# Attention rows in descending order, with the next group's K and V projections beside the short rows

## The diff under test

The rows of a group go from 15 down to 0, and row i's scores stand beside the transposes of row i + 1. The K and V projections of the next group no longer stand in one stretch: they are put, by a table, beside rows 11 to 0, four tiles at a time, each chunk of four once the current group's keys and values of those columns are no longer read. Row 15 of the next group is scored in the tail of this one, beside what is left of rows 1 and 0. For each head the probabilities of a row are packed to i + 1 tiles, which leaves the ends of both buffers free for staging. In the last group the second layernorm, its transposes and the FFN weights' transposes are spread over rows 9 to 0; the FFN goes from the last chunk of rows to the first, its first two gate and up products stand within the tail of attention, and its loop has them two steps ahead of the down products in place of one. The arithmetic is the same. Steps named here: `kr` is the root of the K norm (formerly part of `kn`), `split` cuts the weights in high and low parts, `finish` issues the last products of a row, `end` the normalising of one head on POOL.

```diff
--- before.py
+++ after.py
...
+def place(i):
+    return NT - 1 - i
...
+    steps += [("q_scale", top), ("kT", 3), ("q", top - 1), ("q_square", top - 1)]
+    for h in range(GH):
+        steps += [("score", top, h, b) for b in range(len(score_blocks(top)))]
+        steps += beside_row(top, h, True)
+        if h == 0:
+            steps.append(("v", 3))
+    return steps
...
+def beside_row(i, h, more):
+    one, two = (i - 1) % NT, (i - 2) % NT
     steps = []
+    if h == 1 and (more or i >= 2):
+        steps.append(("q", two))
+    if h == 0 and (more or i >= 1):
+        steps += [("q_sums", one), ("qT", one)]
+    steps.append(("end", i, h))
+    if h == 0 and (more or i >= 1):
+        steps.append(("q_scale", one))
+    if h == 1 and (more or i >= 2):
+        steps.append(("q_square", two))
+    return steps
+def next_head():
+    return {(14, 1): [("split", 2)], (12, 1): [("split", 0)],
+            (11, 0): [("kv", 12)], (11, 2): [("kv", 13)], (10, 0): [("kv", 14)], (10, 2): [("kv", 15)],
+            (9, 0): [("kr", 3)], (9, 2): [("kn", 3)], (8, 1): [("kT", 3)], (7, 0): [("v", 3)],
+            (7, 1): [("kv", 8)], (7, 2): [("kv", 9)], (6, 0): [("kv", 10)], (6, 2): [("kv", 11), ("kr", 2)],
+            (5, 1): [("kn", 2)], (5, 2): [("kT", 2)], (4, 0): [("v", 2)], (4, 1): [("kv", 4)], (4, 2): [("kv", 5)],
+            (3, 0): [("kv", 6)], (3, 2): [("kv", 7), ("kr", 1)], (2, 1): [("split", 1)], (2, 2): [("kn", 1)], (1, 0): [("kT", 1)],
+            (1, 1): [("v", 1), ("kv", 0)], (1, 2): [("kv", 1), ("kv", 2)], (0, 0): [("kv", 3), ("kr", 0)], (0, 2): [("kn", 0)]}
+def second_layernorm():
+    def norm(*tiles):
+        return [("norm", t) for t in tiles]
+    return {(14, 1): [("split", 2)],
+            (9, 1): [("stats", 12, 16), ("root", 12, 16)], (7, 0): [("pads",)],
+            (6, 0): norm(15, 14), (6, 1): [("nT", 7)], (6, 2): norm(13, 12), (6, 3): [("nT", 6)],
+            (5, 0): [("stats", 8, 12), ("root", 8, 12)], (5, 1): [("ffw", 2)], (5, 2): [("ffw", 5)] + norm(11, 10), (5, 3): [("nT", 5)],
+            (4, 0): norm(9, 8), (4, 1): [("nT", 4)], (4, 3): [("ffw", 8)],
+            (3, 1): [("ffw", 0)], (3, 3): [("ffw", 1)],
+            (2, 2): [("stats", 4, 8), ("root", 4, 8)],
+            (1, 0): [("ffw", 6)] + norm(7, 6), (1, 1): [("ffw", 7)], (1, 2): [("nT", 3)] + norm(5, 4), (1, 3): [("ffw", 3)],
+            (0, 0): [("nT", 2)], (0, 1): [("ffw", 4)]}
...
+    for i in range(NT - 2, -1, -1):
+        above = i + 1
         for h in range(GH):
-            scores = [("score", i, h, b) for b in range(len(score_blocks(i)))] if i < NT else []
-            tiles = quarter(i, h)
-            steps += scores
-            if i == NT and h == 0:
-                steps.append(("inv",))
-                if last:
-                    steps += [("norm", t) for t in range(4)]
-            if i >= 2 and 0 in tiles:
-                finish(i - 2)
-            if i == NT and h == 0:
-                steps += beside(-1)
+            steps += [("score", i, h, b) for b in range(len(score_blocks(i)))]
+            tiles = quarter(above + 1, h)
+            if i <= NT - 3 and 0 in tiles:
+                finish(i + 2)
             for j in tiles:
-                steps.append(("pT", i - 1, j))
+                steps.append(("pT", above, j))
                 if j >= 1 and projections:
                     steps.append(("wo", projections.pop()))
-                products.append((i - 1, j))
+                products.append((above, j))
                 if len(products) > LAG:
                     steps.append(("pv",) + products.pop(0))
-                if i == NT:
-                    steps += beside(j)
-            if h == 1 and i < NT - 2:
-                steps.append(("q", i + 2))
-            if h == sums_head and i < NT - 1:
-                steps.append(("q_sums", i + 1))
-            if h == 0 and i < NT - 1:
-                steps.append(("qT", i + 1))
-            if i < NT:
-                steps.append(("end", i, h))
-            if h == sums_head and i < NT - 1:
-                steps.append(("q_scale", i + 1))
-            if h == 1 and i < NT - 2:
-                steps.append(("q_square", i + 2))
-            if (i, h) == (NT - 1, 3) and not last:
-                steps.append(("split", 0))
-            if (i, h) == (0, 2):
-                steps.append(("split", 2))
-            if last and h == 3 and i < NT and i % 4 == 1 and i > 4:
-                steps += [("stats", i - 5, i - 1), ("root", i - 5, i - 1)]
-    finish(NT - 1)
+            steps += beside_row(i, h, not last) + beside.get((i, h), [])
     if last:
-        steps += [("ffw", n) for n in (3, 4, 5)]
-        steps += [("wo", NT - 1), ("stats", NT - 1, NT), ("root", NT - 1, NT), ("norm", NT - 1)]
-        return steps + [("gate_up", 0, 0), ("nT", 7)]
-    return steps + [("kT", 3), ("qT", 0), ("v", 3), ("wo", NT - 1)]
+        steps += [("inv",)]
+        finish(1)
+        steps += [("pT", 0, 0), ("gate_up", 0, 0), ("wo", projections.pop()), ("pv", 0, 0), ("outT", 0)]
+        steps += [("stats", 1, 4), ("root", 1, 4), ("gate_up", 0, 1), ("wo", 0), ("stats", 0, 1), ("root", 0, 1)]
+        steps += [("norm", t) for t in (3, 2, 1)] + [("ff", 0, 0), ("norm", 0), ("nT", 1), ("nT", 0)]
+        return steps
+    top = NT - 1
+    steps.append(("kT", 0))
+    for h in range(GH):
+        steps += [("score", top, h, b) for b in (3, 2, 1, 0)]
+        if h == 0:
+            finish(1)
+        if h == 1:
+            steps += [("pT", 0, 0), ("wo", projections.pop())]
+        if h == 2:
+            steps += [("pv", 0, 0), ("outT", 0)]
+        steps += beside_row(top, h, True)
+        if h == 2:
+            steps += [("v", 0)]
+    return steps + [("wo", 0)]
...
-        rows = even[:, 0:NT * HID].rearrange("p (t c) -> p t c", c=HID)
-        kv_rows = rows
-        rest = even[:, NT * HID:]
-        squares = rest[:, 0:NT * D].rearrange("p (t d) -> p t d", d=D)
-        gate_raw = rest[:, 0:MT * HID].rearrange("p (m c) -> p m c", c=HID)
-        up_raw = rest[:, MT * HID:2 * MT * HID].rearrange("p (m c) -> p m c", c=HID)
+        first_rows = even[:, 0:NT * HID].rearrange("p (t c) -> p t c", c=HID)
+        last_rows = even[:, 7 * GH * P:7 * GH * P + NT * HID].rearrange("p (t c) -> p t c", c=HID)
+        staged = odd[:, 12 * GH * P:16 * GH * P].rearrange("p (t c) -> p t c", c=HID)
+        raw = odd[:, 8 * GH * P:8 * GH * P + 2 * MT * HID]
+        gate_raw = raw[:, 0:MT * HID].rearrange("p (m c) -> p m c", c=HID)
+        up_raw = raw[:, MT * HID:2 * MT * HID].rearrange("p (m c) -> p m c", c=HID)
+        def prob(i, h, a, b):
+            at = h * (i + 1) * P
+            return (even, odd)[i % 2][:, at + a:at + b]
+        def norm_rows(part):
+            return last_rows if part is final else first_rows
+        def kv_rows(part, t):
+            return first_rows[:, t, :] if part is first else staged[:, t % 8, :]
+        def kv_chunk(part, c):
+            return first_rows[:, 4 * c:4 * c + 4, :] if part is first else staged[:, 4 * (c % 2):4 * (c % 2) + 4, :]
         down_raw = w_raw[:, 0:CT * IPAD].rearrange("p (r i) -> p r i", i=IPAD)
-        ffw = [(kT_hi, kT_lo), (v_hi, v_lo), (w_hi, w_lo)]
+        ffw = [(kT_hi[:, BANK:], kT_lo[:, BANK:]), (v_hi[:, 4 * D:], v_lo[:, 4 * D:]), (w_hi[:, :], w_lo[:, :])]
...
-                        nc.scalar.activation(squares[:, t, :], bank[:, 0:D], ACT.Square, accum_out=k_ssq[:, t:t + 1])
-                        nc.scalar.activation(kv_rows[:, t, :], bank[:, 0:2 * D], ACT.Copy).then_inc(slot_free, 1)
+                        row = kv_rows(part, t)
+                        nc.scalar.activation(bank[:, 2 * D:3 * D], bank[:, 0:D], ACT.Square, accum_out=k_ssq[:, t:t + 1])
+                        nc.scalar.activation(row, bank[:, 0:2 * D], ACT.Copy).then_inc(slot_free, 1)
...
-                            act.wait_ge(pv_done, PBUFS + g * pvs + pv[("pv", NT - 1, 4 * c + 3)] + 1)
+                            act.wait_ge(pv_done, PBUFS + g * pvs + pv[("pv", 4 * c, 4 * c)] + 1)
...
-            with act.Fori(0, NCH) as k:
-                for m in range(MT):
-                    a = m % 2
-                    g_bank = slot_bank[2 * a]
-                    act.wait_ge(gate_full, k * MT + m + 1)
-                    nc.scalar.activation(ff_tanh[:, a, :], g_bank[:, :], ACT.Tanh, scale=gate_half[:, m:m + 1])
-                    nc.scalar.activation(ff_gate[:, a, :], g_bank[:, :], ACT.Copy,
-                                         scale=gate_half[:, m:m + 1]).then_inc(gate_read, 1)
-                    act.wait_ge(up_read, 2 + k * MT + m + 1)
-                    act.wait_ge(down_step, k * MT + m + 1)
-                    nc.scalar.activation(pT_hi[:, a, :], ff_hidden[:, a, :], ACT.Copy).then_inc(ff_hi, 1)
+            with act.Fori(0, NCH - 1) as k:
+                for m in range(1, MT):
+                    gated(k, m)
+                gated(k + 1, 0)
+            for m in range(1, MT):
```

(94 more changed lines are left out.)

137 lines of the change are left out of this document (79 added, 58 removed), and 3 rows, old and new, of the table steps.

## The computation

```python
# attention; x is (1, 2048, 256)
x = _layernorm(x0)
q = rms_norm((x @ Wq).reshape(1, 2048, 16, 128), gq)
k = rms_norm((x @ Wk).reshape(1, 2048, 4, 128), gk)
v = (x @ Wv).reshape(1, 2048, 4, 128)
k, v = jnp.repeat(k, 4, axis=2), jnp.repeat(v, 4, axis=2)
attn = jnp.einsum('bqhd,bkhd->bhqk', q, k) * 128 ** -0.5
attn = softmax(where(causal, attn, -inf))
x1 = x0 + jnp.einsum('bhqk,bkhd->bqhd', attn, v).reshape(1, 2048, 2048) @ Wo
# FFN
y = _layernorm(x1)
g = (y @ gate_w.T) * gate_s
u = (y @ up_w.T) * up_s
out = x1 + ((silu(g) * u) @ down_w.T) * down_s
```

## The kernel as it stood

| what | us |
|---|---|
| median of 3 runs | 1475.56 (1475.11 to 1476.31) |
| profiled execution, its own time | 1475.27 |
| its span in the trace | 1473.5 |
| TensorE (PE) busy | 1413.5 (96%) |
| VectorE (DVE) busy | 1102.2 (75%) |
| ScalarE (ACT) busy | 983.1 (67%) |
| GpSimd (POOL) busy | 503.7 (34%) |
| chain that ended last, share on PE | 86% |

### Its profile

How to read it: one execution, slowest core, us unless ns; L and a number is a source line. 1 busy time by engine, 2 the same in 40 slices (tenths; PEclk the granted TensorE clock), 3 DMA queues, 4 the chain that set the end, 5 groups by cost and what they waited for, 6 DMA issues and landing times.

```text
span 1473.5 us, 28827 instructions
## 1 busy us (share of the span) xinstructions
PE 1413.5 (96%) x8260; PEld 1218.3 (83%) x8260; DVE 1102.2 (75%) x2996; ACT 983.1 (67%) x2350; POOL 503.7 (34%) x623
## 2 busy tenths in 40 slices
PE   5899999999999999999899999999999999999997
PEld 5788888888788888888788888889788888877886
DVE  6887777776687777776687777776787877777555
ACT  5677676776577676776577677676677776764443
POOL 3644333332544333332544333332554333320000
PEclk9999999999899999999999999999999999999999
DMA  4000000000000000000000000000000000010000
GB/s 115 16 2 1 1 2 1 1 1 24 16 2 1 1 1 1 1 1 24 16 2 1 1 1 1 1 1 1 21 1 1 1 1 1 1 38 7 15 14 29
DMA packets 13601, 13.66 MB, mean 9 GB/s; under 512 B 2432, under 2 KB 12160, under 8 KB 13440
## 3 DMA queue, kind: packets, MB, share of 16 engines
q1 hardware_dynamic: 11680, 11.73, 2.5%
q10 hardware_dynamic: 1760, 0.01, 0.1%
HBM read 9.64 MB, written 2.10 MB: 8 GB/s over the span
## 4 chain that ended last, share of the span: by engine, by line
PE 86%; DVE 5%; ACT 4%; issue 3%; POOL 1%; DMA 0%; ACTq 0%; DVEq 0%; POOLq 0%; SPq 0%
PE slot L896 37%; PE tslot L967 17%; PE outT L996 8%; PE outT L992 8%; PE outT L993 7%; PE tslot L1008 2%; PE tslot L1009 2%; PE tslot L1015 2%; PE tslot L896 2%; ACT pT_hi L633 1%; ACT probs_odd L625 1%; DVE block_max L783 1%; DVE slot L779 1%; ACT probs_even L625 1%; PE outT L896 1%
## 5 line engine op out<-in xcount | busy, mean ns | idle before, releaser
L807 DVE TENSOR_TENSOR pT_lo<-tslot,pT_hi 128x512 fp32r<-128x512 f32 x544 | 373.7, 687 | 167.7 <-ACT pT_hi L633 166.0
L633 ACT ACTIVATE pT_hi<-tslot 128x512 fp32r<-128x512 f32 x544 | 325.6, 599 | 167.7 <-PE tslot L967 165.9
L542 POOL TENSOR_SCALAR probs_odd<-probs_odd,row_inv 128x256 f32<-128x256 f32 (+8 forms) x156 | 164.9, 1062 | 355.0 <-DVE row_inv L702 354.9
L542 POOL TENSOR_SCALAR probs_even<-probs_even,row_inv 128x384 f32<-128x384 f32 (+11 forms) x152 | 150.3, 993 | 316.5 <-DVE row_inv L702 316.1
L625 ACT ACTIVATE probs_odd<-slot,bias,q_scale 128x512 f32<-128x512 f32 (+2 forms) x320 | 237.0, 743 | 29.5 <-DVE scaled_max L796 26.9
L896 PE MATMUL slot<-kT_hi,qT_hi 128*128 128x512 f32 (+2 forms) x640 | 243.6, 381 | 12.1 <-ACT probs_even L625 6.7
L992 PE MATMUL outT<-pT_hi,v_hi 128*128 128x512 f32 x544 | 249.3, 458 | 0.1
L625 ACT ACTIVATE probs_even<-slot,bias,q_scale 128x384 f32<-128x384 f32 (+3 forms) x320 | 222.3, 698 | 38.5 <-DVE scaled_max L796 36.5
L783 DVE TENSOR_REDUCE block_max<-slot 128x1 f32<-128x384 f32 (+2 forms) x384 | 219.9, 600 | 19.5 <-PE slot L896 18.3
L896 PE MATMUL slot<-kT_lo,qT_hi 128*128 128x512 f32 (+2 forms) x640 | 232.5, 363 | 0.0
L896 PE MATMUL slot<-kT_hi,qT_lo 128*128 128x512 f32 (+2 forms) x640 | 232.5, 363 | 0.0
(11 more groups left out here) (116 smaller groups left out, 2431.4 us busy)
## 6 DMA issues: line engine op xcount, KB each, us to landing
x<-in_L_attn_x_dram SPq DMA_DIRECT2D x4, 512.0 KB, 7.1
w_raw<-in_L_attn_Wq_dram SPq DMA_DIRECT2D x4, 512.0 KB, 3.9
w_raw<-in_L_attn_Wo_dram SPq DMA_DIRECT2D x4, 512.0 KB, 3.8
out_dram<-x SPq DMA_DIRECT2D x16, 128.0 KB, 1.7
w_raw<-in_L_ffn_down_w_dram SPq DMA_DIRECT2D x1, 704.0 KB, 4.3
probs_even<-in_L_ffn_gate_w_dram SPq DMA_DIRECT2D x1, 640.0 KB, 4.8
probs_even<-in_L_ffn_up_w_dram SPq DMA_DIRECT2D x1, 640.0 KB, 6.0
w_raw<-in_L_attn_Wk_dram SPq DMA_DIRECT2D x4, 128.0 KB, 2.3
```

The lines of the kernel that those rows point to most:

```text
L542: nc.gpsimd.tensor_scalar(row, row, row_inv[:, i % 2, h:h + 1], 1.0, ALU.mult, ALU.mult).then_inc(probs_ready, 1)
L633: nc.scalar.activation(pT_hi[:, n % PBUFS, :], bank[:, :], ACT.Copy).then_inc(t_hi, 1)
L807: nc.vector.tensor_tensor(pT_lo[:, n % PBUFS, :], bank[:, :], pT_hi[:, n % PBUFS, :].bitcast(fp32), ALU.subtract).then_inc(t_free, 1)
```

## Expected

The prediction took TensorE to bound the kernel, busy for 96% of the span. From 1475.6 us it took off 32 us of idle and clock loss and added 8 us for row 15: 1452 us, range 1436 to 1469 us.

## On the chip

The edit cost 3.0% of the run time.

The kernel got slower: 1518.82 us, the median of 4 runs (1517.82 to 1524.18), beside 1475.34 us before in the same comparison. The ratio is 1.0302, with a 95% interval of 1.0277 to 1.0327. The prediction had said 1452 us, within 1436 to 1469 us.

A forecast was written before the change was run, and what follows sets the result against it.

The forecast's parts named there:

- the old pile-up: Between groups and before the FFN: TensorE's idle time and lower clock, 32 us together, most of it expected back.
- the K and V projections ... move beside short rows, where TensorE is full: At short rows: projections heavy on TensorE, light on other engines, fit there, removing the pile-up; VectorE busy 17 of 20 us.
- The prediction's own way to the other side: Short rows become bound by VectorE and GpSimd latency, TensorE idles some 10 us per group: about 1488 us; slower, chance 0.09.
- row 15, 8 us at the changes of group and nothing at the start: Row 15's scores, little beside them: 1.3 us stalls in two of four heads, 2.7 us per group change; start even.
- the FFN starts on rows whose layernorm is long done: Before the FFN: descending order removes the pile-up there, counted as 5.0 us idle and 3.4 us clock within the 32.

## Looking back

### Why the prediction was wrong

**The main cause.** TensorE waits 38 us longer (98.0 us of idle time, 60.0 before). The new order puts work with long chains on the other engines where TensorE has little else to do, and three places hold most of it: the scores of row 15 at the head of each group, the norm of the next group's keys beside the short rows, and the second layernorm beside the last group's short rows. With the exponentials of row 15 freed from the head's maximum and taken first on ScalarE, the kernel took 1504.3 us in place of 1518.8. With the K norm of groups 1 to 3 left out it took 1509.0 us. With the second layernorm left out, 3 us of transposes included, it took 1503.0 us. With all three (and one more edit in row 15 that gave nothing) it took 1474.1 us, about the time of the kernel before. TensorE's idle time fell by 29.8 of the 38.0 us with it; the rest came from shorter busy time, part of it from a higher clock.

**Right in part: the old pile-up goes.** The prediction counted 32 us of idle time and low clock between the groups and ahead of the FFN and took most of it as won. The waits that had stood there ("issue", the weights' and values' split, the copied queries: 12.6 us) are gone from the list. Of the clock, the three changes of group got about half back: one window of 0.91 at each, 5.4 us by the prediction's own count, where that had been 11.8 us. Ahead of the FFN the clock fell to 0.74 in one window, 5.2 us, where 3.4 had been counted. But the prediction took a removed wait for removed idle time: at the first change of group TensorE idles 12.1 us from 340 to 440 us, where 6.0 us had been counted.

**Wrong: "the K and V projections ... move beside short rows, where TensorE is full".** A full TensorE in one window says that it had work, not that the chains on the other engines have slack. VectorE was busy 17 of 20 us there, which the prediction noted and gave no price. The keys' norm now ends after TensorE could use the keys: it waits 10.0 us for the normed keys of groups 1 to 3, for which it had not waited before, and leaving this norm out gives back 9.8 us. The prediction's own way to the other side was near: short rows bound by VectorE and GpSimd, 10 us of idle time in each of four groups, 1488 us, with a chance of 0.09 for slower. But the waits for GpSimd's normalising did not fall when the K norm was left out, so it was the keys, and not the short rows' own probabilities, that this norm held up for TensorE. The 1519 us came of this with the next two steps.

**Wrong in size: row 15, 8 us at the changes of group and nothing at the start.** The prediction priced a head's stall as one maximum and one exponential, 1.3 us, in two of four heads, and counted the start as even. At each change TensorE stalls for row 15's exponentials three times (1.50, 1.45 and 3.05 us at the first), 16.9 us in the three changes. At the start four stalls of 1.84, 3.91, 2.17 and 2.16 us stand one after another, and the clock is 0.83 and then 0.91 in these windows: the stretch from 40 to 100 us lost some 10 us more than before, in idle time and clock. The longest of them has more in it than the maximum, as VectorE first idled 2.54 us for the high part of the values, whose copy stood behind a head's exponentials on ScalarE. At the changes of group the term left out ScalarE's queue, where row 15's exponentials stand behind the copies of outT and qT. With the exponentials freed from the head's maximum alone the kernel took 8.1 us less, nearly all of it at the start; with them ahead of those copies too it took 6.4 us less again. Of ScalarE, the Trainium skill says in "PSUM — Partial Sum Buffer", section "Engine vs sequencer instructions", that its queue, like VectorE's and GpSimd's, is strict FIFO; the trace of the kernel with the freed exponentials agrees: a block's maximum was there at 375.77 us, and its exponential started at 378.59 us, behind the two copies, for the first of which ScalarE had idled 3.29 us.

**Wrong: "the FFN starts on rows whose layernorm is long done".** That holds for its first chunk. But the layernorm steps of the rows from 15 down to 4 now stand beside rows 9 to 0 of the last group, where VectorE is busy 16.7 of 20 us (1360 to 1380 us), and those of rows 0 to 3 stand bare ahead of the first down product. Waits for GpSimd's normalising in that stretch are 11.2 us, and 5.1 us without the layernorm. The way to the FFN alone is worth little: with the layernorm of rows 0 to 3 left out the kernel took 1515.5 us, as a wait of 3.4 us for the first hidden tile stood behind the one that was taken away.

**What stays open.** Row 15 keeps a stall ahead of row 14, 1.9 to 3.7 us at the three changes of group. Moving the values' split out of its way left the time no lower (1507.5 us); that the stall is the plain pace of 16 maxima and 16 exponentials with little else for TensorE was only argued. The waits for GpSimd's normalising outside the last group (8.6 us) and the 7.0 us for the low part of the transposed probabilities were not taken up. Of the 5.8 us of longer busy time on TensorE no run says what they are. The kernel before was not run without its norms or with freed exponentials, so it is not shown that the same edits would give nothing there. The packed probabilities and the FFN's products two steps ahead were not run alone; TensorE is full in the FFN's windows both before and after.

### What to carry to other kernels

Before work is moved into a stretch because the main engine is busy there, look at what the other engines must deliver in that stretch and how soon: here the keys' norm ended after TensorE could have used it and cost 10 us. The traces also suggest, though no run tested it, that a long row is worth most next to serial work: an order that starts each group with the longest row, when its predecessor is the shortest, takes away what could fill TensorE beside either. And where one item of work fills every buffer, list per engine what stands in its queue ahead of the instruction that frees the first buffer, since the stall can come from there and not from a single latency.

### What the runs showed of the hardware that was not expected

A 128x512 fp32r product shows a duration of some 0.39 us in the profile, but in a stream the next one starts after 0.23 us (380.13, 380.36, 380.60 us in row 15). A block of scores, three such products, thus takes 0.7 us of TensorE, four blocks 2.8 us, while ScalarE needs 4 x 0.76 = 3.0 us for their exponentials, and VectorE 0.69 us for the masked block and 1.87 us for the other three maxima: with nothing beside it, row 15 is not a stretch in which TensorE is clearly the slow engine. The Trainium skill, in "TensorE: Matmul & The Clock Gate", section "Wait — 56ns, not 53.3ns?", gives 215.7 ns from start to start for 512 columns at 2.4 GHz; the trace has some 15 ns more for these products.

The root on GpSimd that scales the queries, 128x4 elements raised to a power, took 1.01 us, more than the 0.80 us of normalising 128x640 probabilities; in this kernel such a root stands in the chain of every row.
